# Mask tables moved into GpSimd's turn, one wait taken out of VectorE, other filler products

### What is the reference?

```python
# x: (4, 750, 192)
def tok(x):        # token mixer with a convolution of 4 taps, silu, two gated products, a norm
    xe = einsum('bld,ed->ble', x, W_in)                    # 192 -> 384
    h = silu(conv_depthwise(xe, conv_w, taps=4, pad=1) + conv_b)   # 749 tokens remain
    y = (silu(h @ W_x.T) * silu(h @ W_z.T)) @ W_out.T
    return gamma * (y - mean(y)) / (std(y) + 1e-6) + beta
def attn(x):       # 12 heads of 16, causal softmax
    ...
def ffn(x):        # 3 attention experts of 64 features, causal, one with a conv on q,
    ...            # one with 4 more keys; a gate picks 2 of 3 for each token
h = tok(x)
h = h + attn(layernorm(h))
h = h + ffn(layernorm(h))
```

### What does the change do?

GpSimd no longer makes the mask factors at its start, but as a step of its own, `tr`, which stands in the order behind the first conv of block 2 and counts on a semaphore of its own, `marks`. VectorE's wait for `made` goes; `s1` steps with a diagonal wait for `marks`. TensorE's `xp` gets a wait for `zeroed`. The order is otherwise the same (the letters behind `!` have moved by one). WARMERS has other steps and counts: 26 fillers instead of 13.

```diff
-    m += [[("ws", n)] for n in range(MI)] + [[("fz",)], gate()[:-1], [("ho",)]]
+    m += [[("ws", n)] for n in range(MI)] + [[("tr",)], [("fz",)], gate()[:-1], [("ho",)]]
...
-    acaXcb2za2AYybd2bzyAe2dcefcf2Zdy2Bg2dgB2eC2eAzfzAfBCg2D3g2C2g2BDgE2DE4j3il2E2m2Eo3hk2oEn3Hpon2H2npJp3I2n
+    acaXc!b2za2AYybd2bzyAe2dcefcf2Zdy2Bg2dgB2eC2eAzfzAfBCg2D3g2C2g2BDgE2DE4j3il2E2m2Eo3hk2oEn3Hpon2H2npJp3I2
...
-WARMERS = {('xp', 1, 0, 0): 1, ('xp', 1, 1, 0): 1, ('s2', 0, 0, 0, 2): 1, ('s2', 0, 0, 1, 0): 1, ('ot', 1): 2,
-           ('yt', 2, 1): 1, ('fk', 2, 1): 2, ('fq', 1, 1): 2, ('px', 1, 0): 2}
+WARMERS = {('xp', 1, 0, 0): 5, ('s2', 0, 0, 0, 2): 1, ('xp', 0, 0, 1): 1, ('ot', 1): 3, ('xp', 1, 1, 0): 1,
+           ('s2', 0, 0, 1, 0): 1, ('v', 0): 1, ('fk', 2, 1): 2, ('s1', 0, 1, 3, 0, 1): 1,
+           ('s2', 2, 0, 0, 2): 1, ('px', 1, 0): 1, ('yt', 2, 1): 1, ('sf', 2, 0): 1, ('p', 1): 1, ('n2', 1): 1,
+           ('sf', 1, 0): 1, ('fq', 1, 1): 1, ('vg', 1): 1, ('sf', 2, 2): 1}
...
-        N_MADE = 9 + len(CONSTS)
+        N_MADE = 4 + len(CONSTS)
...
                 elif what == "xp":
+                    pe.wait_ge(zeroed, 2)
                     pe.wait_ge(*done("ws", n))
...
                 elif what == "s1":
+                    if v == u:
+                        pe.wait_ge(marks, 5)
...
             dve.wait_ge(c_in, 16)
-            dve.wait_ge(made, N_MADE)
...
             nc.gpsimd.memset(stack[:, :, 1, :, 0:2].bitcast(F32), -1.0).then_inc(zeroed, 1)
-            then(nc.gpsimd.memset(tri_q[:, :], 0.0))
-            for t in (both, first, beyond, between):
-                then(nc.gpsimd.memset(t[:, :], 0.0))
-            select(tri_q[:, :], 0, -1, 1, NEG).then_inc(made, 1)
-            for o in range(2):
-                ...
-                pool.wait_ge(made, 5 + 2 * (o + 1))
             for n, v in enumerate(CONSTS):
                 nc.gpsimd.memset(expo[:, n, :], v).then_inc(made, 1)
-            pool.wait_ge(made, N_MADE)
...
+                elif what == "tr":
+                    then(nc.gpsimd.memset(tri_q[:, :], 0.0))
+                    for t in (both, first, beyond, between):
+                        then(nc.gpsimd.memset(t[:, :], 0.0))
+                    select(tri_q[:, :], 0, -1, 1, NEG).then_inc(marks, 1)
+                    for o in range(2):
+                        r = slice(64 * o, 64 * o + 64)
+                        then(select(first[r, :], 0, 1, -2, 1.0, ALU.not_equal))
+                        for b in range(2):
+                            then(select(both[r, :], -b, 1, -2, 1.0, ALU.not_equal))
+                        select(beyond[r, :], 1, -1, 2, NEG).then_inc(marks, 1)
+                        select(between[r, :], -1, 1, -2, NEG, ALU.not_equal).then_inc(marks, 1)
+                        pool.wait_ge(marks, 1 + 2 * (o + 1))
```

More of the change, by code:

```diff
@@ L169 @@
 ORDER = merged(r"""
-    acaXcb2za2AYybd2bzyAe2dcefcf2Zdy2Bg2dgB2eC2eAzfzAfBCg2D3g2C2g2BDgE2DE4j3il2E2m2Eo3hk2oEn3Hpon2H2npJp3I2n
-    M!KLpoLqLqWL2qoLWJMKLqLWrLpW2rL2W2rMW3LrLNsMsNW4M2WGWNWsNW2sMOMW2ONW2MFOWOM2WNOWtOWMO2WtNOtNWNOW3N2P2W4P
-    tPNW%PWP3W(2&2(3P2W2MWQ3W5x2(Q2W2Q3u(WQ2W6,W3,R2wRwvR/)V2+*+2*/U+3/U#2+-2:3N;3T.2<2-#S$#2,=]#.?#2={>2[@|
-    ^?2_[@}[@
+    acaXc!b2za2AYybd2bzyAe2dcefcf2Zdy2Bg2dgB2eC2eAzfzAfBCg2D3g2C2g2BDgE2DE4j3il2E2m2Eo3hk2oEn3Hpon2H2npJp3I2
+    nM#KLpoLqLqWL2qoLWJMKLqLWrLpW2rL2W2rMW3LrLNsMsNW4M2WGWNWsNW2sMOMW2ONW2MFOWOM2WNOWtOWMO2WtNOtNWNOW3N2P2W4
+    PtPNW&PWP3W)2(2)3P2W2MWQ3W5x2)Q2W2Q3u)WQ2W6-W3-R2wRwvR:*V2,+,2+:U,3:U$2,.2;3N<3T/2=2.$S%$2->^$/@$2>|?2][
+    }_@2{][~][
 """)
@@ L480, in audio_tower @@
         masks = sem("masks")
+        marks = sem("marks")
         warmed = sem("warmed")
```

### What does the profiler show before the change?

How to read it: one execution, slowest core, us unless ns; L and a number is a source line. 1 busy time by engine, 2 the same in 40 slices (tenths; PEclk the granted TensorE clock), 3 DMA queues, 4 the chain that set the end, 5 groups by cost and what they waited for, 6 DMA issues and landing times. The chain is left out here.

```text
span 169.7 us, 3351 instructions; the slowest of 8 cores (168.5 to 169.7 us)
## 1 busy us (share of the span) xinstructions
PE 153.4 (90%) x1172; PEld 108.6 (64%) x1177; DVE 113.2 (67%) x245; ACT 91.0 (54%) x161; POOL 48.8 (29%) x98
## 2 busy tenths in 40 slices
PE   7967799899989999999999899998998999988990
PEld 2534689898859765656567474544446775877960
DVE  5389971563396799997887967855404596766362
ACT  3373964117428814665664757885891024578800
POOL 7770352320045015612220503205210010384000
PEclk9999999999999999999999999999999999999998
DMA  5793752000000000000000000000000000000001
GB/s 142 175 288 65 177 136 39 0 2 0 4 2 0 0 0 6 3 9 7 0 10 0 0 0 7 3 7 3 2 0 4 0 0 2 4 0 0 4 23 45
DMA packets 6468, 4.95 MB, mean 29 GB/s; under 512 B 2959, under 2 KB 6136, under 8 KB 6453
## 3 DMA queue, kind: packets, MB, share of 16 engines
q1 hardware_dynamic: 5955, 4.34, 10.7%
q10 hardware_dynamic: 498, 0.41, 0.8%
HBM read 4.38 MB, written 0.36 MB: 28 GB/s over the span
## 5 line engine op out<-in xcount | busy, mean ns | idle before, releaser
L1116 ACT ACTIVATE pt<-ps 125x750 f32<-125x750 f32 (+2 forms) x42 | 32.0, 796 | 11.8 <-PE ps L877 11.5
L1290 DVE TENSOR_REDUCE mpart<-ps 125x2 f32<-125x750 f32 (+2 forms) x30 | 27.5, 938 | 4.3 <-PE ps L854 3.1
L800 PE MATMUL ps<-hs,ws 128*128 128x376 f32 x108 | 20.7, 342 | 3.2 <-DVE hs L1242 1.1
L800 PEld LDWEIGHTS ps<-hs,ws 128*128 128x128 f32 x108 | 18.4, 188 | 5.0 <-DVE hs L1242 1.6
L1569 POOL TENSOR_SCALAR_AFFINE_SELECT pt<-pt 125x500 f32<-125x500 f32 x16 | 10.2, 637 | 33.3 <-ACT pt L1116 33.3
L854 PE MATMUL ps<-ks,qs 64*125 64x376 f32 (+2 forms) x108 | 17.4, 360 | 1.1 <-ACT pt L1116 0.5
L900 PE MATMUL ps<-pt,vaug 125*32 125x375 f32 (+2 forms) x216 | 17.6, 418 | 0.1
L877 PE MATMUL ps<-qs,ks 64*125 64x376 f32 (+2 forms) x108 | 15.8, 355 | 1.6 <-DMA qs<-rowsd 0.7
L877 PEld LDWEIGHTS ps<-qs,ks 64*125 64x125 f32 x108 | 8.7, 182 | 9.0 <-DVE mpart L1290 3.2
L854 PEld LDWEIGHTS ps<-ks,qs 64*125 64x125 f32 x108 | 9.2, 181 | 7.5 <-issue 2.5
L1290 DVE TENSOR_REDUCE m<-ps 125x2 f32<-125x750 f32 (+2 forms) x12 | 10.8, 934 | 1.3 <-PE ps L738 1.3
(11 more groups left out here) (218 smaller groups left out, 293.2 us busy)
## 6 DMA issues: line engine op xcount, KB each, us to landing
W<-w_dram SPq DMA_DIRECT2D x3, 384.0 KB, 7.9
R<-rows_dram SPq DMA_DIRECT2D x1, 626.5 KB
W<-w_dram SPq DMA_DIRECT2D x1, 432.0 KB, 9.6
W<-w_dram ACTq DMA_DIRECT2D x2, 144.0 KB, 3.5
W<-w_dram SPq DMA_DIRECT2D x1, 288.0 KB, 10.0
W<-w_dram SPq DMA_DIRECT2D x4, 72.0 KB
xT<-xt_dram SPq DMA_DIRECT2D x2, 141.4 KB, 3.3
xT<-xt_dram SPq DMA_DIRECT2D x1, 279.8 KB, 7.6
```

The source lines that it names most:

```text
L800: mm = nc.tensor.matmul(d[:, BANK * s:BANK * s + FCUT], gated(wsum[a], n)[:, k, 128 * s:128 * (s + 1)], hsum[low][:, k, u], start=(k == a ...
L1116: ins = nc.scalar.activation(heads_pt[:, n % PSLOTS, h:h + heads, a:HALF].rearrange("p (k o) c -> p o k c", o=2), ring(key)[0:P, :].rearra ...
L1290: ins = nc.vector.tensor_reduce(dst, ring(key)[0:P, :].rearrange("p (o k c) -> p o k c", o=2, k=pairs)[:, :, :, 0:n], AX.X, ALU.max)
```

### How fast was the old version?

| | |
|---|---|
| time, median of 3 | 171.8 us (171.39 to 173.49) |
| profiled execution | 171.47 us; span of its slowest core 169.7 us |
| busy | TensorE 153.4 us (90%), VectorE 113.2 (67%), ScalarE 91.0 (54%), GpSimd 48.8 (29%) |
| 0 to 8.5 us | TensorE 7.25 of 8.50 us, VectorE 3.68, GpSimd 6.23 |
| 13 to 19 us | TensorE 3.95 of 6.00 us, VectorE 5.86, GpSimd 0.00 |
| 60 to 100 us | TensorE 38.00 of 40.00 us, VectorE 35.04 |
| mean granted clock of TensorE | 0.983 (core 7) to 1.000 (cores 3, 4); 0.995 on core 0, which is profiled |

### Faster or slower?

Run time stayed within half a per cent, up by 0.38%.

| | before | changed |
|---|---|---|
| time, median of 20 runs | 171.66 us | 172.19 us |
| ratio, 95% interval | 1 | 1.0038 (1.0026 to 1.0051) |
| core spans of the profiled run | 168.5 to 169.7 us | 168.7 to 170.4 us |
| TensorE busy | 153.4 us (90%) | 157.1 us (92%) |

A forecast was written before the change was run, and what follows sets the result against it. The prediction took VectorE to lead where the change acts, with TensorE stalling behind its chain. It summed 171.8 - 0.9 + 0.2 + 0.5, less about 0.3 of clock and wait filled, to 171.3 us, range 170.0 to 172.6 us.

The forecast's parts named there:

- The failed step: GpSimd's second convolution: ScalarE gates it at 19.6 us, so masks running from about 12.8 to 18.4 us should be done in time.
- The saving at 20 us: TensorE's stalls behind VectorE's chain: VectorE's first convolution starts 1.4 us sooner, of which 0.9 us is kept.
- Contention: GpSimd's moved mask work beside VectorE, about 12.8 to 18.4 us: charged 0.2 us.
- The fillers: After the first stage, some eleven more and two fewer; about half fall into existing waits, the rest cost some 0.5 us.
- The strongest way to the other side: Masks stretch VectorE's operations in 12 to 18 us, eating the 0.9 us, and every filler costs its full 0.2 us: 173.0 us.

### Why was the prediction wrong?

The forecast was 171.3 us with a range of 170.0 to 172.6, a small gain. The kernel became slower: ratio 1.0038 (1.0026 to 1.0051), 172.19 us. The time lay in the range, the direction did not hold.

**The main cause: the mask factors stand in GpSimd's queue ahead of its second convolution, and TensorE waits for that convolution.** ScalarE had its inputs ready at 17.69 us, GpSimd was busy with masks until 19.58, the convolution ended at 23.39, and TensorE, which takes over that block's PSUM bank (its result memory) and waits for the convolution's end before it does, stood still for 1.91 us until 23.49. (ScalarE had read the bank by 17.69 us; a wait for that alone was not tried.) Where TensorE came later, on one core at a lowered clock in a run of the changed kernel with the 13 fillers of before, the profile names GpSimd's convolution as what ended a wait of 0.61 us. With the mask step alone moved to a place behind GpSimd's first norm work, and everything else as changed, the stall was 0.23 us and the kernel took 170.2 us, 0.9932 of the kernel before. With the masks left at the start and only VectorE's wait removed it took 170.11 us, 0.9943. So removing VectorE's wait gains about 1.0 us (0.0057 of 171.38; the interval allows 0.5 to 1.5), about 1.2 us in the kernel with the masks later, and the place of the masks takes it back and more. It does not hang on lowered clocks: cores with a mean clock of 0.99 or more have spans of 168.83 us in the mean in the kernel before, 167.73 with the wait alone removed and 167.68 with the masks later, but 169.71 and 169.32 us in two variants that left the masks ahead of the convolution (one with the 13 fillers of before, one with eight more fillers in the stall).

**The failed step** was "ScalarE gates GpSimd's next conv at 19.6 us, so the masks themselves should be done in time". 19.6 us was when ScalarE was ready in the kernel before. But ScalarE's work there follows VectorE's, which the change moves forward; on the profiled core it was ready at 17.69 us. The forecast moved VectorE and TensorE by over a microsecond and left the third engine of the same chain where it was. The masks were also forecast to end at 18.4 us and ended at 19.58: GpSimd's first convolution ahead of them took 3.66 us instead of 3.03, and they themselves 6.15 us instead of 5.5. So they were in the way by 1.9 us, of which 0.7 us come from ScalarE's earlier end and 1.2 us from their own later one. They cost TensorE 1.47 us, measured from VectorE's first conv to the `xp` step (15.65 us, and 14.18 with the masks later).

**The saving at 20 us** was forecast as 0.9 us, and its size was about right, in part by luck: with VectorE's wait alone removed, the transposes of `hn`, which end this stage, came 0.86 us sooner in the mean of the cores (39.53 instead of 40.39 us). Two things that the forecast left out pull opposite ways. VectorE's conv started 0.2 to 1.3 us sooner, by core: 7.73 to 8.84 us instead of 9.07 on all. The wait had hidden that the first products come at different times on the cores: the conv starts about 0.77 us after ScalarE's first tap begins, which was at 6.96 to 8.07 us. The forecast took one core's 6.89 us for all, and the time is that of the slowest core. The other is a gain: with the earlier start, VectorE's conversion of `ws` begins just ahead of GpSimd's conv and takes 0.68 us on every core, where before it began behind the start of GpSimd's conv and took 0.68 to 1.49 us.

**Contention** was charged with 0.2 us to VectorE for running beside the masks, from a subtraction that had taken 1.74 us beside GpSimd's convolution and 0.95 us alone. The charge fell on the wrong engine. VectorE's convolutions in that stretch took 1.89 us (three instructions) and 3.69 us (six), as before. VectorE's subtraction beside the masks took 0.95 us and its next one, begun beside them, 0.97; it is GpSimd whose select of `tri_q` took 0.64 us instead of 0.29, and whose convolution took 3.73 us instead of 3.19. In "SBUF — State Buffer", section "SBUF: two separate sides", the Trainium skill says that a VectorE instruction with two SBUF inputs and a GpSimd instruction that reads SBUF share a pair of ports under an exclusive lock, and that the one that starts first keeps it for its whole instruction. The trace agrees in direction: `ws` began at 19.41 us, ahead of the convolution at 19.66, and it was the convolution that grew, by 0.54 us; how much of that is the lock was not tested.

**The fillers** were charged with 0.5 us. They cost nothing that can be seen: with the old 13 instead of the new 26 the kernel took 172.25 us, 1.0051 (1.0028 to 1.0074) of the kernel before, and from the first transposes to the end the mean of the cores was 128.90 us, against 128.65 us with the new ones. Ahead of `xp(1,0,0)`, which opens the run of 24 products before the stall, there are five instead of one; with one, TensorE waits 0.94 us for VectorE there, so the others fall into a wait. Behind the first stage the change adds ten fillers and drops two; the forecast counted eleven and two.

**The strongest way to the other side** named the masks in the same stretch, but had them stretch VectorE's operations, and these kept their times; what came about was the order of GpSimd's own work. Its 173.0 us doesn't add up either: 171.3 + 0.9, and nine fillers at 0.2 us in place of 0.5 us in all, make 173.5 us.

**What stays open**: on the profiled core the 24 products behind the stall took 5.90 us instead of 4.35, at a granted clock of 0.89 from 24 to 40 us (0.50 from 25 to 28 us). With eight fillers put into the stall the time stayed at 172.39 us and cores with a lowered clock remained. Spans with a mean clock of 0.986 or less were 14 of 160 in the changed kernel, 10 of 72 in it with the 13 fillers of before, 8 of 88 with the stall filled, 15 of 264 before, but none of 64 with the masks later and 1 of 80 with the wait alone removed. So they are rarer where GpSimd's second convolution comes early, and some of the 0.65 us may be clock; what brings it on was not found.

### What carries over to other kernels?

When a wait goes, move every engine of the chain forward before asking whether a step fits into a gap: a gap measured in the old trace shrinks by what the chain gains. Work that nobody needs for 30 us belongs behind the last step that a busy engine waits for, or ahead of the first; GpSimd had both here, and with these the kernel was 1.2 and 1.0 us faster than before. A wait on something constant can hide that the cores get their first products at different times: read the start on all of them.

### What did the runs show of the hardware?

- The first products are ready 1.1 us apart on the cores (ScalarE's first tap at 6.96 to 8.07 us in one execution of the changed kernel), and in no fixed order: core 6 was the latest there and the earliest, at 6.69 us, in the kernel before. Late inputs are the likely cause (on cores 5 and 6 the first transfers of x landed 3.4 and 4.1 us after issue in the median); it was not tested.
- GpSimd's mask step, 16 short instructions with waits between them, took 5.5 us at the kernel's start, where VectorE ran only memsets and then nothing, and 6.15 us beside VectorE's convolutions.
- A stall of 1.9 us on TensorE left seven of eight cores at the full clock (1.00 from 24 to 40 us) in the profiled execution, and filling it changed neither the time (172.39 us) nor, clearly, the share of cores with a lowered clock (8 of 88, and 14 of 160).
